# When the planned order of a DLRM tower kernel lets the transposes of a pair stand alone

## The chip, the cores and the metric

One core of one Trainium2 chip runs the kernel. The metric is device time in microseconds (us) of one execution; the median of 3 runs stands for the kernel.

## What is computed

For each of 2,048 rows of a batch, 32 embedding rows of 64 numbers are gathered from 32 tables. For every pair i < j of the 32 features there is a 64 x 64 matrix W, and z is the bilinear product of the two embeddings. The 496 values z and 16 dense values go through a small MLP.

```python
e = jnp.stack([tbl_0[ids[:, 0]], ..., tbl_31[ids[:, 31]]], axis=1)      # 2048 x 32 x 64
idx_i, idx_j = np.triu_indices(32, k=1)
left = jnp.einsum('bpd,pde->bpe', e[:, idx_i, :], W)
z = jnp.sum(left * e[:, idx_j, :], axis=-1)                             # 2048 x 496
h = jnp.concatenate([z, dense_ctx], axis=1)
h = jnp.maximum(h @ W_top1 + b_top1, 0.0)                               # 512 wide
h = jnp.maximum(h @ W_top2 + b_top2, 0.0)                               # 256 wide
y = h @ W_top3
```

All of it is float32.

## The kernel before

**Blocks.** The batch is cut into five blocks of 128, 384, 512, 512 and 512 rows (WIDE, L23). The 32 features form 16 pairs. Per block and pair, GpSimd (POOL) issues the indirect gathers (L648), 8 for a block of 512 rows. They land in `kept` for pairs 0 to 3, and otherwise in `raw`, which has four slots; a slot is filled again when its pair has been transposed (L634). The last four pairs of the last block go into the other `kept` buffer.

**Transposes of a pair.** TensorE (PE) transposes the gathered rows of a pair into the one PSUM bank `side`: one transpose of 128 x 128 for each 128 rows (`turn`, L691 to L711, L710). ScalarE copies the bank to `x` (`take_x`, L899). The bank `side` also serves the MLP pieces of the block before (`top`, L828), so each user waits until the copy of the one before is over (`side_free`, L677).

**Products.** A product is a step of the plan. There are three kinds. A near product (L733, L734) multiplies W by the transposed x of a pair, and VectorE multiplies the result by another pair (L1001). A cross product (L747, L748) has x as the stationary side and multiplies by the `kept` rows on VectorE (L1010); its sums over 64 elements are taken by ScalarE (L913) and in part by VectorE (L1042). A mirrored product, in the last block only (L760, L1025), is summed by halving on POOL (L660, L669), which starts only when all gathers have been issued. Results go through a ring of three double banks `left`, so PE can be three products ahead of VectorE. The last block has 124 steps, as have the two before it.

**Sums.** A burst (`burst`, L841) adds four near products up with 16 narrow matmuls into `z_sum` (L778). A buffer of seven slots holds near products that wait for it.

**The order.** All of PE's order, and with it that of the other engines, is written by a planner that runs before the kernel is built (`schedule`, L154 to L379). It keeps a clock of its own for each engine (`pe`, `dve`, `act`, `pool`) from costs written into it, and before each step it decides in a loop what PE does ahead of the step's product. `behind` (L301) is how far VectorE's clock is ahead of PE's, that is, how much work waits for VectorE. In order, the loop tries: sums, when the buffer is full or enough wait (L308), with the transposes of a pair ahead of them if these may come; the transposes of the fourth chunk of the block before (L312); an MLP piece (L321); and the transposes of a pair by themselves (L323). `may_turn` (L259) allows a pair if its rows have landed at least AHEAD = 3 on the planner's clock before, and, for a pair of the next block, if the `x` it overwrites is used up. Another loop (L285) forces transposes when no product can be issued without them. In `land` (L172) the planner counts the landing of pair g + 1 only after pair g has been transposed. Mirrored products may come once the last pair's landing is known and passed and pair 11 of the last block is transposed (L283), and they are spread over the steps from 32 on (MIRROR_FROM, L280).

`TURN_BY(t, i)` (L149) is a number of pairs: 16 for every block, in proportion to the step, and 2 more, with the step put 8 forward. At L323 transposes come by themselves only while fewer pairs than that have been transposed.

Of the kernel before, what the change touches and what calls it, by code (L numbers as in the profile page):

```python
# [17 lines left out]
PAIRS = F // 2  # L18
# [49 lines left out]
STEPS = [NEARS[t] + CROSSES[t] + (len(MIRRORS) if t == LAST else 0) for t in range(BLOCKS)]  # L68
# [76 lines left out]

    return ACT_SEGS if t < LAST else EARLY_SEGS if k < EARLY else LATE_SEGS


def TURN_BY(t, i):  # L149

    return PAIRS * (t + (i + 8) / STEPS[t]) + 2


def schedule():  # L154
# [6 lines left out]
    pool, pe, dve, act, side, kind = 4.0, 0.0, 0.0, 0.0, 0.0, None  # L161
    turned, landed, ready_x, left_done, act_done, folded = [], [], [], [], [], []
# [3 lines left out]
    def change(to):  # L166
        nonlocal pe, kind
        if kind != to:
            pe += {"x": 0.16, "z": 0.12}.get(to, 0.2)
        kind = to  # L170
# [13 lines left out]
    def take(wide):  # L184

        nonlocal act, side
        act = max(act, pe + 0.1) + 0.2 + wide / 1200
        side = act + 0.1

    def turn(where):  # L190
        nonlocal pe
        g = len(turned)
        jobs.setdefault(where, []).append(("turn", g))
        pe = max(pe, landed[g] + 0.1, side)
        change("x")
        pe += 0.112 * SUBS[g // PAIRS]
        take(WIDE[g // PAIRS])
        turned.append(pe)
        ready_x.append(act)
        if g + 1 < BLOCKS * PAIRS:  # L200
            land(g + 1)
# [9 lines left out]
    def sum_dve(where, most, until):  # L211
        nonlocal dve
        while for_dve:
            t, k = for_dve[0]
            cost = (64 * (SEGS - act_segs(t, k)) + 60) / 960
            if len(for_dve) <= most and dve + cost > until:
                break
            dve += cost
            dve_sums.setdefault(where, []).append(for_dve.pop(0))

    def sums(where):
        nonlocal pe, bursts
        t = max(v for v in range(BLOCKS) if NSTART[v] <= BURST * bursts)
        b = bursts - NSTART[t] // BURST
        if CHUNK_END[t][1] == 2 * b:

            sum_act(where, 0, sum(c >= (t, (8 - KEPT) * SUBS[t]) for c in [c[:2] for c in for_act]))
            sum_dve(where, sum(c >= (t, (8 - KEPT) * SUBS[t]) for c in for_dve), 0)
            pe += 0.9
        jobs.setdefault(where, []).append(("sums", (t, b)))  # L230
        pe = max(pe, near_done[BURST * bursts + 3] + 0.1)
        change("z")
        pe += 1.706 * WIDE[t] / BANK
        bursts += 1
        if 2 * b + 2 in CHUNK_END[t]:
            take(WIDE[t])

    land(0)
    for t in range(BLOCKS):
# [10 lines left out]
        def make(where):  # L250
            nonlocal pe
            o, h = todo.pop(0)
            jobs.setdefault(where, []).append(("piece", (t - 1, o, h)))
            pe = max(pe, side)
            change("top")
            pe += max(3.43 * WIDE[t - 1] / PARTS[t - 1] / BANK, 1.5) if o < MLPS - 1 else 0.43
            take(WIDE[t - 1] / PARTS[t - 1])

        def may_turn():  # L259
            g = len(turned)  # L260
            if g >= BLOCKS * PAIRS or g // PAIRS > t + 1 or pe < landed[g] + AHEAD:
                return False
            n = g % PAIRS
            return g // PAIRS == t or near > last_near[n] and len(here) > last.get(n, 0) + 3 \
                and (n < KEPT or far >= (n - KEPT + 1) * SUBS[t])

        for i in range(STEPS[t]):
# [26 lines left out]
            if t == LAST and i == STEPS[t] - 2:  # L294
                jobs.setdefault(where, []).append(("second", 0))
                change("x")
                pe = max(pe, folded[-1], side) + 0.45
                take(WIDE[t])

            while True:  # L300
                behind = dve - pe  # L301
                pending = NSTART[t] + near - BURST * bursts
                may_sum = pending >= BURST and near_done[BURST * bursts + 3] < pe + 0.3

                late = pending - 5 if may_sum and t else -9
                made = len(PIECES[t - 1]) - len(todo)
                slow = (i + 4) * (len(PIECES[t - 1]) + 0.5) / STEPS[t] - made if todo and crossed and side <= pe else -9
                if pending >= PSLOTS and can_near or late >= 0 and behind > 2.2 - 0.5 * late and late >= slow:  # L308
                    if may_turn() and side <= pe:
                        turn(where)  # L310
                    sums(where)
                elif not crossed and bursts >= NSTART[t] // BURST and side <= pe \  # L312
                        and len(act_done) >= CSTART[t] and act_done[CSTART[t] - 1] < pe:

                    sum_dve(where, sum(c[0] == t for c in for_dve), 0)
                    jobs.setdefault(where, []).append(("fourth", t - 1))
                    change("x")
                    pe += 0.112 * SUBS[t - 1]
                    take(WIDE[t - 1])
                    crossed = True  # L320
                elif slow > 0 and behind > 2.2 - 0.7 * slow or slow > 2:  # L321
                    make(where)
                elif may_turn() and side <= pe and behind > 1.5 and len(turned) < TURN_BY(t, i):  # L323
                    turn(where)
                else:
                    break
# [3 lines left out]
            if u >= RING and left_done[u - RING] + 0.1 > pe:  # L330
                pe = left_done[u - RING] + 0.2
# [8 lines left out]
            if what == "near":  # L340
# [5 lines left out]
                pe = max(pe, ready_x[t * PAIRS + (n if m is not None else 4 * n + 3)]) \  # L346
# [33 lines left out]


ORDER, JOBS, ACT_SUMS, DVE_SUMS, SUMMED_AHEAD = schedule()

NEAR_DONE = [[START[t] + ORDER[t].index(j) + 1 for j in range(NEARS[t])] for t in range(BLOCKS)]
# [751 lines left out]
```

## Time and profile before

| | us |
|---|---|
| median of 3 runs | 804.86 |
| lowest and highest run | 804.64, 805.55 |
| the profiled execution | 805.22 |
| its span, first to last instruction | 803.4 |
| TensorE busy | 764.6 |
| VectorE busy | 649.7 |
| ScalarE busy | 606.2 |
| GpSimd busy | 571.4 |

The span is one execution recorded instruction by instruction. Busy time is a union of instruction spans. The ends of matmuls are modelled, so the distance between the starts of two passes says more than the length of one: a float32 matmul shows as two passes, and a product of two matmuls as two passes each, with the two matmuls side by side.

### The profile page before, as it was taken

What the parts mean: (1) busy time and instruction counts of PE and PEld (TensorE: products, weight loads), DVE (VectorE), ACT (ScalarE), POOL (GpSimd) and SP (SyncE); (2) the same over time, 40 slices, a digit from 0 to 9 for tenths busy, and PEclk for the clock granted to TensorE, in tenths of its full rate; (3) what the DMA queues carried; (4) which work ended last, traced back from release to release, by engine and by line L of the source; (5) the groups of instructions that cost most, each with busy time, mean ns of one, the idle gap of its engine ahead of it and who ended that gap; (6) DMA issues with size and microseconds to landing.
All of it is one profiled execution on the core that took longest, in us unless ns stands there. A gap on an engine that the chain in (4) does not pass through costs nothing. (4 is left out here: it accounts for less than half of the span.)

```text
span 803.4 us, 16168 instructions
## 1 busy us (share of the span) xinstructions
PE 764.6 (95%) x4468; PEld 320.3 (40%) x4468; DVE 649.7 (81%) x769; ACT 606.2 (75%) x4620; POOL 571.4 (71%) x628
## 2 busy tenths in 40 slices
PE   2888899999999999999999999999999999999998
PEld 1455343444433333333334444444333444334333
DVE  1577688898887788889897888889889899999960
ACT  1467297789778787888876988788887686886982
POOL 6777777777777777777777777777677712999840
PEclk9999999999999999999999999999999999999999
DMA  4771211111222121111132121111132101000000
GB/s 131 217 247 29 53 47 29 45 28 28 48 54 53 28 54 28 28 27 27 28 81 53 27 54 27 28 28 28 24 74 62 28 8 27 0 2 1 21 9 1
DMA packets 27435, 36.45 MB, mean 45 GB/s; under 512 B 10608, under 2 KB 13856, under 8 KB 27344
## 3 DMA queue, kind: packets, MB, share of 16 engines
q0 software_dynamic: 16384, 16.81, 9.9%
q1 hardware_dynamic: 10672, 18.50, 7.8%
q8 instruction: 36, 0.59, 0.3%
q14 instruction: 55, 0.45, 0.2%
q10 hardware_dynamic: 288, 0.10, 0.1%
HBM read 26.97 MB, written 0.01 MB: 34 GB/s over the span
## 5 line engine op out<-in xcount | busy, mean ns | idle before, releaser
L913 ACT ACTIVATE cprods<-cprods 128x64 f32<-128x64 f32 x2236 | 535.3, 244 | 21.4 <-DVE cprods L1010 21.4
L913 ACT ACTIVATION_READ_ACCUMULATOR cprods<-cprods 128x1 f32 x2236 | 425.2, 190 | 0.0
L648 POOL DMA_INDIRECT raw<-in_tbl,idx x352 | 332.2, 944 | 111.2 <-issue 106.1
L1001 DVE TENSOR_TENSOR prods<-left,x 128x1024 f32<-128x1024 f32 (+2 forms) x328 | 312.5, 983 | 55.0 <-PE left L734 40.6
L1010 DVE TENSOR_TENSOR cprods<-left,kept 128x1024 f32<-128x1024 f32 x192 | 232.9, 1219 | 64.7 <-PE left L748 56.3
L733 PE MATMUL left<-x,w 64*128 64x512 f32 (+2 forms) x656 | 274.6, 523 | 9.1 <-DVE cprods L1010 6.4
L734 PE MATMUL left<-x,w 64*128 64x512 f32 (+2 forms) x656 | 275.0, 524 | 0.0
L747 PE MATMUL left<-w,x 64*128 64x512 f32 x384 | 206.2, 624 | 4.2 <-DVE cprods L1010 1.8
L748 PE MATMUL left<-w,x 64*128 64x512 f32 x384 | 206.6, 625 | 0.0
L648 POOL DMA_INDIRECT kept<-in_tbl,idx x160 | 151.1, 945 | 51.8 <-issue 48.2
L733 PEld LDWEIGHTS left<-x,w 64*128 64x128 f32 x656 | 108.0, 189 | 148.4 <-issue 76.2
L778 PE MATMUL z_sum<-prods,sel 128*32 128x512 f32 (+2 forms) x1392 | 136.6, 511 | 0.0
L734 PEld LDWEIGHTS left<-x,w 64*128 64x128 f32 x656 | 108.0, 189 | 0.0
L747 PEld LDWEIGHTS left<-w,x 64*128 64x128 f32 x384 | 62.4, 187 | 110.4 <-issue 55.9
L899 ACT COPY x<-side 128x512 f32<-128x512 f32 (+2 forms) x80 | 39.7, 496 | 74.4 <-PE side L710 71.8
L1042 DVE TENSOR_REDUCE cz<-cprods 128x4 f32<-128x256 f32 (+1 forms) x196 | 77.0, 428 | 0.2
L660 POOL TENSOR_TENSOR raw<-raw 128x1024 f32<-128x1024 f32 (+4 forms) x40 | 41.0, 1025 | 33.0 <-DVE raw L1025 30.5
L748 PEld LDWEIGHTS left<-w,x 64*128 64x128 f32 x384 | 62.4, 187 | 0.0
L778 PEld LDWEIGHTS z_sum<-prods,sel 128*32 128x32 f32 x1392 | 36.0, 110 | 61.5 <-issue 47.2
L812 PE MATMUL side<-z,w 128*128 128x256 f32 (+2 forms) x192 | 47.9, 393 | 0.0
L660 POOL TENSOR_TENSOR x<-x 128x1024 f32<-128x1024 f32 (+4 forms) x40 | 41.2, 1030 | 3.9 <-DVE x L1025 1.4
L812 PEld LDWEIGHTS side<-z,w 128*128 128x128 f32 x192 | 32.7, 190 | 23.4 <-issue 16.2
(47 smaller groups left out, 394.6 us busy)
## 6 DMA issues: line engine op xcount, KB each, us to landing
mixed<-x SPq DMA_DIRECT2D x48, 128.0 KB
raw<-in_tbl,idx POOLq DMA_INDIRECT x352
w<-in_w_pairs SPq DMA_DIRECT2D x5, 768.0 KB, 4.5
kept<-in_tbl,idx POOLq DMA_INDIRECT x160, 2.4
mixed<-x SPq DMA_DIRECT2D x16, 96.0 KB
w<-in_w_pairs SPq DMA_DIRECT2D x2, 640.0 KB, 5.7
w<-in_w_top SPq DMA_DIRECT2D x1, 1024.0 KB
w<-in_w_pairs SPq DMA_DIRECT2D x2, 448.0 KB, 3.5
```

What stands on the lines that cost most here:

```text
L648: pool.indirect_dma_start(rows, None, tables[2 * n + h], bass.IndirectOffsetOnAxis(ap=idx[:, i:i + 1], axis=0),).then_inc(landed, 16)
L660: nc.gpsimd.tensor_tensor(v[:, :, 0:n], v[:, :, 0:n], v[:, :, n:2 * n], ALU.add).then_inc(folded, 1)
L733: nc.tensor.matmul(left_bank(u, 0, wide), w[low, c:c + P], x_pair(t, m, low), start=True, stop=True)
L734: nc.tensor.matmul(left_bank(u, 1, wide), w[high, c:c + P], x_pair(t, m, high), start=True, stop=True).then_inc(left_ready, 1)
L747: nc.tensor.matmul(left_bank(u, 0, BANK), x[low, cols], w[low, c:c + KEPT_COLS], start=True, stop=True)
L748: nc.tensor.matmul(left_bank(u, 1, BANK), x[high, cols], w[high, c:c + KEPT_COLS], start=True, stop=True).then_inc(left_ready, 1)
L778: last = nc.tensor.matmul(z_sum[32 * g:32 * g + 32, 0:WIDE[t]], sel[:, 30 - 2 * s:62 - 2 * s], moving, start=(s == 0 and c < 2), stop=(r + ...
L812: return nc.tensor.matmul(bank, w1[:, c * H1 + j * P:c * H1 + (j + 1) * P], part(t, h, z_chunk(t, c)), start=(c == Z_ORDER[0]), stop=(c == ...
L913: last = nc.scalar.activation(one, one, ACT.Copy, accum_out=cz[:, c:c + 1])
L1001: nc.vector.tensor_tensor(prods_both(q, wide), left_both(u, wide), by, ALU.mult).then_inc(prods_ready, 1)
L1010: nc.vector.tensor_tensor(cprods_segs(q, 0, SEGS).rearrange("p (a n) -> p a n", a=2), left_both(u, BANK), by.rearrange("p (a n) -> p a n", ...
L1042: last = nc.vector.tensor_reduce(cz[:, cols[e]:cols[e] + more], cprods_segs(CSTART[t] + k, e, e + more).rearrange("p (a n) -> p a n", n=D) ...
```

## The change

The function TURN_BY goes. At L323 transposes of a pair by themselves no longer depend on the number of pairs that have been transposed, and they want more work waiting for VectorE, 1.8 in place of 1.5 on the planner's clock.

```diff
@@ -146,10 +146,6 @@
     return ACT_SEGS if t < LAST else EARLY_SEGS if k < EARLY else LATE_SEGS
 
 
-def TURN_BY(t, i):
-
-    return PAIRS * (t + (i + 8) / STEPS[t]) + 2
-
 
 def schedule():
 
@@ -320,7 +316,7 @@
                     crossed = True
                 elif slow > 0 and behind > 2.2 - 0.7 * slow or slow > 2:
                     make(where)
-                elif may_turn() and side <= pe and behind > 1.5 and len(turned) < TURN_BY(t, i):
+                elif may_turn() and side <= pe and behind > 1.8:
                     turn(where)
                 else:
                     break
```

## Rows read from the trace of the kernel before

**Rows 1.** The page: each engine's busy us (share of the span) and instructions.
```profile
span 803.4 us, 16168 instructions
...
PE 764.6 (95%) x4468; PEld 320.3 (40%) x4468; DVE 649.7 (81%) x769; ACT 606.2 (75%) x4620; POOL 571.4 (71%) x628
```

**Rows 2.** Busy time by stretch: stretch, length, engines (xcount), clock, DMA share, GB/s.
```profile
225.00:412.00 187.00, 184.81 (x973) 68.27 (x971) 159.81 (x173) 152.22 (x1165) 141.29 (x151) 1.00 0.17 39
412.00:597.00 185.00, 184.92 (x1000) 75.54 (x996) 155.66 (x170) 151.54 (x1155) 138.56 (x147) 1.00 0.17 39
597.00:680.00 83.00, 82.91 (x428) 34.70 (x424) 76.32 (x83) 61.22 (x463) 40.39 (x42) 1.00 0.15 36
680.00:773.00 93.00, 89.72 (x419) 33.97 (x418) 88.63 (x96) 78.69 (x633) 85.23 (x111) 1.00 0.03 7
```

**Rows 3.** Timeline of PE around a transpose group that comes alone.
```profile
232.74 0.59 PE L733 MATMUL left<-x,w 64*128 64x512 f32 x1
...
233.27 0.66 PE L710 MATMUL side<-ident,raw 128*128 128x128 f32 x4
233.85 0.69 PE L733 MATMUL left<-x,w 64*128 64x512 f32 x1
...
234.39 0.59 PE L733 MATMUL left<-x,w 64*128 64x512 f32 x1
```

**Rows 4.** Timeline of PE around a transpose group ahead of sums.
```profile
590.93 0.66 PE L710 MATMUL side<-ident,raw 128*128 128x128 f32 x4
591.52 1.92 PE L778 MATMUL z_sum<-prods,sel 128*32 128x512 f32 x16
593.37 0.69 PE L733 MATMUL left<-x,w 64*128 64x512 f32 x1
```

**Rows 5.** The same view of a burst of sums without a transpose group.
```profile
242.69 1.92 PE L778 MATMUL z_sum<-prods,sel 128*32 128x512 f32 x16
244.54 0.69 PE L747 MATMUL left<-w,x 64*128 64x512 f32 x1
```

**Rows 6.** Timeline of PE where a product starts late: the first of 20.
```profile
274.78 0.59 PE L733 MATMUL left<-x,w 64*128 64x512 f32 x1
...
275.21 0.59 PE L733 MATMUL left<-x,w 64*128 64x512 f32 x1
...
275.78 0.69 PE L733 MATMUL left<-x,w 64*128 64x512 f32 x1
```

**Rows 7.** The same view, the last of the 20.
```profile
588.83 0.66 PE L747 MATMUL left<-w,x 64*128 64x512 f32 x1
```

**Rows 8.** Groups: line, engine, op, tiles, xcount | busy, mean ns | idle before.
```profile
L1010 DVE TENSOR_TENSOR cprods<-left,kept 128x1024 f32<-128x1024 f32 x192 | 232.9, 1219 | 64.7 <-PE left L748 56.3 <-ACT cprods L913 7.1 <-issue 0.3
...
L1042 DVE TENSOR_REDUCE cz<-cprods 128x4 f32<-128x256 f32 (+1 forms) x196 | 77.0, 428 | 0.2
...
L899 ACT COPY x<-side 128x512 f32<-128x512 f32 (+2 forms) x80 | 39.7, 496 | 74.4 <-PE side L710 71.8 <-issue 2.0
```

**Rows 9.** Timeline of POOL: last gather, first and last of 16 foldings.
```profile
645.84 0.94 POOL L648 DMA_INDIRECT kept<-in_tbl,idx  x1 [0.30 <-issue]
677.26 5.40 POOL L660 TENSOR_TENSOR raw<-raw 128x1024 f32<-128x1024 f32 x5 [30.48 <-DVE raw L1025]
...
772.40 0.39 POOL L669 TENSOR_TENSOR cz<-x 128x16 f32<-128x16 f32 x2
```

**Rows 10.** Timeline of PE: last two transpose groups, first mirrored products.
```profile
669.97 0.66 PE L710 MATMUL side<-ident,kept 128*128 128x128 f32 x4
...
673.38 3.94 PE L760 MATMUL left<-w,x 64*128 64x512 f32 x16
...
696.25 0.66 PE L710 MATMUL side<-ident,kept 128*128 128x128 f32 x4
```

**Rows 11.** Timeline of PE: the transposes of the mirrored sums.
```profile
772.94 0.63 PE L796 MATMUL side<-ident,cz 128*128 128x128 f32 x4 [0.43 <-POOL cz L669]
```

**Rows 12.** Who waited for whom: us in total, times, longest.
```profile
POOL raw L648 <- PE side L710: 4.5, 5, 2.1
```

## The prediction

> **What bounds the kernel now.** I read the page first. TensorE (PE) is busy for 764.6 of 803.4 us, VectorE (DVE) for 649.7 [rows 1]. The table by stretch then shows where each is the limit. From 225 to 597 us, blocks 2 and 3, PE is busy for 369.7 of 372 us while VectorE leaves 56 us unused. From 597 to 680 us, the first half of block 4, VectorE leaves 6.7 us; from 680 to 773 us, with the mirrored products, only 4.4 of 93 us [rows 2]. PE is still called busy there, though a part of that are waits, since the ends of matmuls are modelled. So PE limits blocks 2 and 3, both engines are close in early block 4, and VectorE limits its second half.
>
> The timeline of PE tells what PE's time is made of. Passes of one kind start 0.43 us apart [rows 6], two passes to a product; VectorE needs about 1.22 us for a cross product and 0.43 for its part of the sums [rows 8]. So VectorE falls behind in a run of products and catches up in bursts, MLP pieces and transposes.
>
> **What really changes.** The deleted bound matters more than the threshold. Followed through with the kernel's own arithmetic, the plan before never takes the branch at L323: from block 1 on, len(turned) is above TURN_BY whenever the rest of the condition holds. All 80 transpose groups come either in the loop at L285, because nothing else could run (25 of them), or ahead of sums at L309 (55). At the planner's state after each step, the new condition (more than 1.8 behind, rows landed for 3 on its clock, side bank free) first holds in block 1 at step 90, about 200 us in; up to there the two plans are identical. From there on it holds at 3 separate places in block 1, 9 in block 2, 12 in block 3 and 6 in block 4 (states within two steps counted once). These numbers are the planner's, not times. They say where a group would leave the sums and stand alone; one that does lowers the backlog, so some later openings vanish. I take 20 of the 24 in blocks 1 to 3, and 5 in block 4.
>
> **Price of standing alone.** Alone, the group lasts 0.58 us; the last pass before it takes 0.53 instead of 0.43 us, and the first after it 0.54. That is 0.58 + 0.10 + 0.11 = 0.79 us [rows 3, 6]. Ahead of a burst it lasts 0.59, and the burst's 1.85 us to the next product [rows 4] are those of a burst without it [rows 5]. So standing alone costs 0.20 us more: 20 x 0.20 = 4.0 us in blocks 1 to 3. Bounds are 12 and 24 groups, 2.4 and 4.8 us.
>
> By the rule in the Trainium skill, "TensorE: Matmul & The Clock Gate", Part 2, step 5, the drain of one matmul overlaps the fill of the next, so a change of kind would be free, and the sum would go without these 4.0 us. The trace does not agree: 0.53 against 0.43 us at the same clock. It stands below as a rival of small chance.
>
> **What it gives back there.** The extra pause falls where VectorE has work waiting, so it can replace a wait of PE. Such waits are few: between 260 and 597 us there are 20 places inside a run of products where a pass starts over 0.12 us late, from 0.57 instead of 0.43 at 275.78 us to the one at 588.83, 0.67 us after the pass before, 3.3 us together [rows 6, 7]. I take 2.2 of the 3.3 us, two thirds: openings and waits are about as many, 24 and 20, but will not always lie in the same run of products. Bounds are 0 and 3.3. A group that comes earlier also frees its raw slot earlier, but POOL waited for that only 4.5 us in all, 5 times [rows 12], and pairs have landed long before they are turned in blocks 3 and 4, so this is worth nothing: the reserve of landed pairs covers it. VectorE's smaller idle time in blocks 2 and 3 is worth nothing either while PE is the limit. The copies on ScalarE (L899) move with the groups, and with them SP's transfers into mixed (L570); ScalarE's 25% of idle time [rows 1] hides that, and the planner keeps PE from the side bank until the copy is over in its numbers. If that cover fails, the next group or piece waits up to one copy, 0.50 us [rows 8]; I take none. Sum to 597 us: 4.0 - 2.2 = +1.8 us.
>
> **Block 4.** Here the order of the work changes too. Mirrored products need the last gathers issued in the plan, and the planner counts those as landed only after group 14 is placed (L284). Before, that group is at step 46, 669.97 us, and the mirrored products begin at 673.38 us in a row of four [rows 10], although the last gather was issued at 645.84 us; POOL stands idle for 30.5 us and then folds almost without a break from 677.26 to 772.8 us [rows 9]. With the groups caught up with the landing, group 14 can come near step 34 and mirrored products near step 36, some 15 us earlier.
> - Two gains follow. Near products that ran too early now give way to mirrored ones, so about one burst (1.85 + 0.2 us) moves from the stretch where PE is short to the one where PE waits for VectorE; I take all of these 2.05 us, since PE's part before 680 us is full. And the folding no longer ends last: 0.43 us at 772.94 [rows 11]. Together -2.5 us. The bounds: nothing, and 6.7 us, all that VectorE leaves unused before 680 [rows 2].
> - Two costs: five groups alone, 5 x 0.20 = 1.0 us, and the last group (696.25 us [rows 10]), hidden behind VectorE now, moves to where PE is short, 0.6 us. Together +1.6 us, bounds 0 and 2.0.
>
> **Sum.** +1.8 - 2.5 + 1.6 = +0.9 us, against the profiled execution of 805.22 us (span 803.4 us and 1.8 us around it): 806.1 us. That execution is 0.36 us above the median of 804.86, so on the median's footing the forecast is **805.8 us**. A measurement of this kernel can tell about 0.2% (1.6 us) from no change, so this is a change too small to be measured.
>
> **Rivals.**
> - **The pauses are paid in full.** The waits of PE sit in other runs than the new pauses, or return one run later. Then 24 x 0.20 = 4.8 us in blocks 1 to 3, 1.6 us in block 4, no relief: +6.4, 811.3 us; with the gain of block 4 it is +3.9, 808.8 us. For it: PE waits total only 3.3 us over 337 us, and VectorE has 56 us to spare in blocks 2 and 3 [rows 2]. Against: the pauses are placed exactly where the backlog is largest. It decides once less than 1.5 of the 3.3 us of waits go: 4.0 - 1.5 - 2.5 + 1.6 = 1.6. With milder cases of the same kind, everything over +1.6 us: 0.35.
> - **The last block gains more.** VectorE's idle time before 680 us is halved and the folding is out of the way: 3.4 + 0.4 = 3.8 us; all 3.3 us of waits vanish, and 15 groups stand alone: 3.0 + 1.6 - 3.3 - 3.8 = -2.5, 802.4 us. For it: POOL idles for 30.5 us and then works without a break. Against: VectorE is 95% busy after 680 us [rows 2], so most of the room is before it. With milder cases: 0.26.
> - **A change of kind is free.** The 0.10 us at each end would be waits that happened to fall there: +0.9 without the 25 x 0.20 = 5.0 us is -4.1, 800.8 us. Against: the same 0.5 us stand at both ends of the group [rows 3]. Chance 0.02.
> - **The change does nothing**: excluded as far as the openings are real; the plans differ from step 90 of block 1. That only a few groups move and the time stays at 804.9 us is possible, 0.05, and part of the 0.37 below.
>
> **Numbers.** No measurable change 0.37 (the forecast), slower 0.35, faster 0.28 (0.26 for the last block, 0.02 for the free change of kind). The likeliest case alone spans 803.3 to 806.5. To hold 8 in 10 the range goes down to the free change of kind and up to halfway between the two sums of the first rival: 800.8 to 810.0.
>
> **What would show it.** PE's first difference lies near 200 us. After that, transpose groups with products on both sides: some 20 to 25 from there to 680 us where before there are 6. Bursts start with transposes far less often. Block 3 lasts 0.5 to 1.5 us longer. The first mirrored product comes near 655 to 660 us, POOL's pause shrinks from 30.5 to about 15 us, and the transposes at L796 wait for nobody. I am wrong if block 3 is shorter or over 2 us longer, if the mirrored products still start near 673 us, or if VectorE's idle time in block 4 grows.

## The result: 0.5% faster, and the profile after

The changed kernel takes 800.37 us (median of 5 runs, 800.12 to 802.33), the kernel before 804.98 (804.64 to 805.58). The ratio is 0.9946, with a 95% interval of 0.9934 to 0.9957: 4.6 us less. The forecast was 805.8 us, no measurable change, with a range from 800.8.

The page of the changed kernel, to be read beside [rows 1]:

```profile
span 798.8 us, 16168 instructions
...
PE 757.2 (95%) x4468; PEld 321.0 (40%) x4468; DVE 650.5 (81%) x769; ACT 606.0 (76%) x4620; POOL 573.0 (72%) x628
```

The engines do the same work; PE's busy time is 7.4 us shorter, though no matmul was taken away. What it counted before and does not now are mostly waits, and some 1.6 us of a lower clock near 93 us (below). The table of busy time by stretch, to be read beside [rows 2]:

```profile
225.00:412.00 187.00, 184.24 (x991) 69.86 (x987) 162.47 (x175) 154.13 (x1184) 141.30 (x150) 1.00 0.18 40
412.00:597.00 185.00, 185.00 (x1008) 77.05 (x1004) 157.67 (x171) 153.40 (x1163) 139.88 (x149) 1.00 0.17 38
597.00:680.00 83.00, 81.65 (x408) 34.55 (x408) 76.73 (x85) 65.74 (x501) 56.01 (x62) 1.00 0.12 30
680.00:773.00 93.00, 89.43 (x432) 33.58 (x429) 87.87 (x95) 74.99 (x606) 68.93 (x90) 1.00 0.06 13
```

Over equal stretches VectorE gets more done in blocks 2 and 3: 162.5 and 157.7 us, against 159.8 and 155.7. Where the time comes from shows when the same product is looked up in both kernels. VectorE's timeline holds all 572 products; number 201 (the first of block 2) and number 449 (the first of block 4) are, before:

```profile
227.88 1.23 DVE L1001 TENSOR_TENSOR prods<-left,x 128x1024 f32<-128x1024 f32 x1
```

```profile
601.99 1.22 DVE L1001 TENSOR_TENSOR prods<-left,x 128x1024 f32<-128x1024 f32 x1
```

and in the changed kernel:

```profile
227.10 2.35 DVE L997 TENSOR_TENSOR prods<-left,x 128x1024 f32<-128x1024 f32 x2
```

```profile
596.43 2.35 DVE L997 TENSOR_TENSOR prods<-left,x 128x1024 f32<-128x1024 f32 x2
```

Between them lie 374.1 us before and 369.3 after: blocks 2 and 3 give 4.8 us. From product 449 to the end of the span it is 201.4 and 202.4 us, so block 4 gives nothing. The changed kernel is also 0.8 us ahead at product 201, and that is not the plan's doing. In the profile of the kernel before, the granted clock of PE is at 0.50 of full, the lower of its two levels, from 93.00 to 96.41 us, beginning 0.8 us after a wait of 2.16 us for gathered rows; the changed kernel waits 2.23 us at the same place of the same plan and keeps the full clock. The same burst of sums takes 2.66 us at the lower level and 1.50 at full:

```profile
93.00:96.41 3.41, 3.41 (x20) 0.50 0.13 23
```

```profile
94.00 2.66 PE L778 MATMUL z_sum<-prods,sel 128*32 128x384 f32 x16
```

```profile
92.73 1.50 PE L774 MATMUL z_sum<-prods,sel 128*32 128x384 f32 x16
```

Three other profiles of the changed order (the experiments with block 4 without lone groups, with earlier mirrored products, and with a lighter VectorE) have the lower level there too, and are 0 to 1 us behind the kernel before at product 201. None of this reaches the end, since soon after PE has to wait for rows in both kernels, at the transposes of the tenth pair of block 2, the 42nd group of the kernel, which start at nearly the same time:

```profile
266.88 0.66 PE L710 MATMUL side<-ident,raw 128*128 128x128 f32 x4 [0.96 <-DMA raw<-in_tbl,idx]
```

```profile
266.43 0.66 PE L706 MATMUL side<-ident,raw 128*128 128x128 f32 x4 [2.72 <-DMA raw<-in_tbl,idx]
```

The gain is what follows. From group 42 to product 449 it is 335.1 us before and 330.0 after, 5.1 us less. This stretch repeats closely: 335.2 us in a second profile with the order of before, and 330.0 in two more with the changed one, all at the full clock. Together with 0.45 us at group 42 and the 1.0 us lost afterwards it makes up the 4.6.

What went away shows in PE's timeline. Before, near 343 us, a run of products that ends in transposes and sums:

```profile
342.88 0.59 PE L733 MATMUL left<-x,w 64*128 64x512 f32 x1
...
343.52 0.66 PE L747 MATMUL left<-w,x 64*128 64x512 f32 x1
...
344.03 0.59 PE L747 MATMUL left<-w,x 64*128 64x512 f32 x1
...
344.65 0.67 PE L733 MATMUL left<-x,w 64*128 64x512 f32 x1
...
345.16 0.59 PE L733 MATMUL left<-x,w 64*128 64x512 f32 x1
...
345.71 0.66 PE L710 MATMUL side<-ident,kept 128*128 128x128 f32 x4
346.30 1.06 PE L778 MATMUL z_sum<-prods,sel 128*32 128x512 f32 x8
```

The passes start 0.64, 0.51, 0.62 and 0.51 us apart instead of 0.43. PE is three products ahead and waits for VectorE, twice, and after each wait the next pass is late too, by 0.08. The product at 343.52 us is number 277 and needs the banks of number 274, which VectorE works on until 343.38 us; number 278 starts at 344.65, and VectorE ends number 275 at 344.51:

```profile
342.16 1.22 DVE L1010 TENSOR_TENSOR cprods<-left,kept 128x1024 f32<-128x1024 f32 x1
343.29 2.35 DVE L1001 TENSOR_TENSOR prods<-left,x 128x1024 f32<-128x1024 f32 x2
```

In the changed kernel, near the same time:

```profile
342.53 0.59 PE L743 MATMUL left<-w,x 64*128 64x512 f32 x1
...
343.09 0.66 PE L706 MATMUL side<-ident,kept 128*128 128x128 f32 x4
343.68 0.69 PE L729 MATMUL left<-x,w 64*128 64x512 f32 x1
...
344.21 0.59 PE L729 MATMUL left<-x,w 64*128 64x512 f32 x1
...
344.64 0.59 PE L743 MATMUL left<-w,x 64*128 64x512 f32 x1
...
345.07 0.59 PE L743 MATMUL left<-w,x 64*128 64x512 f32 x1
...
345.50 0.59 PE L729 MATMUL left<-x,w 64*128 64x512 f32 x1
...
345.93 0.59 PE L729 MATMUL left<-x,w 64*128 64x512 f32 x1
...
346.45 1.06 PE L774 MATMUL z_sum<-prods,sel 128*32 128x512 f32 x8
```

The group of transposes comes three products ahead of the sums. From 344.21 us on every pass starts 0.43 us after the last. Counting all passes inside runs of products in blocks 2 and 3 that start more than 0.05 us late, apart from the second pass of a run, there are 84 before, 10.1 us together, and 16 after, 1.7 us. One wait is too long to be put among them: 1.10 us at 254.66 us, in the kernel before and not in the changed one, which costs nothing, since PE waits for rows at group 42 anyway. About half of the 84 are first passes of a product, which wait; the others are the passes right behind a wait. With the long one there are 44 waits: 22 of them end 0.05 or 0.06 us after VectorE has ended the product three before, 13 more within 0.35 us of it, and nine later, for something else.

Lone groups are 15 more in blocks 1 to 3 (plan: 9, 13 and 5, against 6, 6 and 0) and 3 more in block 4. The first difference of the plans is the one foretold, at step 90 of block 1.

Block 4, beside [rows 9] to [rows 11]. PE's timeline and POOL's:

```profile
652.44 0.66 PE L706 MATMUL side<-ident,kept 128*128 128x128 f32 x4
...
654.09 0.66 PE L706 MATMUL side<-ident,kept 128*128 128x128 f32 x4
654.67 1.99 PE L756 MATMUL left<-w,x 64*128 64x512 f32 x8
```

```profile
644.28 0.95 POOL L644 DMA_INDIRECT kept<-in_tbl,idx  x1 [0.30 <-issue]
659.03 3.71 POOL L656 TENSOR_TENSOR raw<-raw 128x1024 f32<-128x1024 f32 x2 [13.81 <-DVE raw L1021]
```

```profile
766.84 0.63 PE L792 MATMUL side<-ident,cz 128*128 128x128 f32 x4 [1.52 <-POOL cz L665]
```

The last two groups stand at 652.44 and 654.09 us, the mirrored products begin at 654.67 instead of 673.38, and POOL pauses for 13.8 us, not 30.5. All this is as foretold in kind (655 to 660 us and about 15 us). But PE waits 1.52 us for POOL's folding at L792, more than the 0.43 before.

### The profile page after: what moved, and what is told of

Its sections match the earlier page's. It is cut to its first block and busy times, and to the rows that moved or that the text cites. A ratio compares the mean times of both kernels' runs of the same rounds, so it can differ in the third digit from the quotient of the medians.

```text
span 798.8 us, 16168 instructions
## 1 busy us (share of the span) xinstructions
PE 757.2 (95%) x4468; PEld 321.0 (40%) x4468; DVE 650.5 (81%) x769; ACT 606.0 (76%) x4620; POOL 573.0 (72%) x628
## 5 line engine op out<-in xcount | busy, mean ns | idle before, releaser
L743 PE MATMUL left<-w,x 64*128 64x512 f32 x384 | 203.9, 616 | 3.3 <-DVE cprods L1006 2.1
L744 PE MATMUL left<-w,x 64*128 64x512 f32 x384 | 204.2, 617 | 0.0
L743 PEld LDWEIGHTS left<-w,x 64*128 64x128 f32 x384 | 63.4, 186 | 100.8 <-issue 56.9
L744 PEld LDWEIGHTS left<-w,x 64*128 64x128 f32 x384 | 63.4, 186 | 0.0
```

The source lines that it names most:

```text
L743: nc.tensor.matmul(left_bank(u, 0, BANK), x[low, cols], w[low, c:c + KEPT_COLS], start=True, stop=True)
L744: nc.tensor.matmul(left_bank(u, 1, BANK), x[high, cols], w[high, c:c + KEPT_COLS], start=True, stop=True).then_inc(left_ready, 1)
```

## The experiments

Ratios are to the kernel before on the same chip in the same hour, with 95% intervals; its median lay between 804.5 and 805.4 us.

### The threshold

Theory: a lone group costs 0.2 us of PE and pays only where PE is about to wait for VectorE. Rival: what helps is that the groups come early, or the details of the plan. The edit, in the changed kernel, with 1.5, 1.0 and 2.1, and later 1.6, 1.7 and 1.9:

```diff
-                elif may_turn() and side <= pe and behind > 1.8:
+                elif may_turn() and side <= pe and behind > 1.5:
```

> The changed kernel with the threshold of before: lone transpose groups at 1.5 instead of 1.8. Lone groups in blocks 1 to 4 by its plan: 11, 15, 14, 6 (changed kernel: 9, 13, 5, 3; before: 6, 6, 0, 0). Theory (the gain of the change is PE's waits for VectorE inside runs of products, late passes of 10.1 us in blocks 2 and 3 before and 1.7 us in the changed kernel): there is hardly any wait left to remove, so the 12 lone groups more in blocks 1 to 3 cost 0.2 us each: 801.5 to 802.8 us, and late passes in blocks 2 and 3 at 0.3 to 1.7 us. Rival (what helps is that groups come early): faster than the changed kernel, 798 to 800.

> The same with the threshold at 1.0: lone groups 10, 15, 17, 16, 5 in blocks 0 to 4. Theory: late passes near zero in blocks 2 and 3, and 22 lone groups more than in the changed kernel in blocks 0 to 3, 4.4 us, less at most 1.7 us: 803 to 805 us. Rival (early groups help): at or below 800.

> The same with the threshold at 2.1, so a lone group comes only when PE is about to wait: lone groups 6, 9, 2, 2 in blocks 1 to 4. Theory: 11 lone groups fewer than in the changed kernel save 2.0 us, but a part of the waits comes back; with 5 lone groups more than before in blocks 2 and 3 out of 12, some 5/12 of the 8.4 us go: 3.5 us less wait than before, 4.9 more than in the changed kernel: 802.5 to 804 us. Rival (the number of lone groups does not matter, the planner's balance does): within 0.8 us of the changed kernel.

> The changed kernel with the threshold at 1.6: lone groups in blocks 1 to 4: 11, 12, 8, 4 (changed kernel 9, 13, 5, 3). Theory (waits removed less 0.2 us for each lone group; best where a group comes just before PE would wait): 4 lone groups more in blocks 1 to 3, and a part of the late passes back as with 1.5: 801 to 802 us. Rival (the time hangs on details of each plan, not on the threshold): outside 800.3 to 802.5.

> The same with the threshold at 1.7: lone groups 9, 14, 7, 4. Theory: 3 lone groups more, late passes in blocks 2 and 3 as few as in the changed kernel (1.7 us): 800.4 to 801.4 us. Rival: outside that by over 0.8 us.

> The same with the threshold at 1.9: lone groups 6, 11, 6, 2; the same plan comes with any threshold from 1.83 to 2.06. Theory: 4 lone groups fewer in blocks 1 and 2, a few late passes more: 800.0 to 801.5 us; late passes of blocks 2 and 3 between 1.7 and 4 us. Rival: outside that by over 0.8 us, or late passes as many as before.

| threshold | lone groups, blocks 1 to 4 | late passes, blocks 2 and 3 | group 42 to product 449, us | us | ratio (95%) |
|---|---|---|---|---|---|
| before | 6, 6, 0, 0 | 84, 10.1 us | 335.1 | | 1 |
| 1.0 | 15, 17, 16, 5 | 49, 5.8 us | 343.6 | 813.55 | 1.0112 (1.0096 to 1.0127) |
| 1.5 | 11, 15, 14, 6 | 29, 3.6 us | 334.2 | 803.16 | 0.9980 (0.9970 to 0.9989) |
| 1.6 | 11, 12, 8, 4 | 34, 3.9 us | 332.2 | 801.37 | 0.9959 (0.9946 to 0.9972) |
| 1.7 | 9, 14, 7, 4 | 34, 3.8 us | 331.1 | 800.40 | 0.9942 (0.9929 to 0.9955) |
| 1.8 | 9, 13, 5, 3 | 16, 1.7 us | 330.0 | 800.37 | 0.9946 (0.9934 to 0.9957) |
| 1.9 | 6, 11, 6, 2 | 34, 3.9 us | 332.0 | 804.44 | 0.9988 (0.9976 to 1.0000) |
| 2.1 | 6, 9, 2, 2 | 62, 7.6 us | 334.2 | 804.13 | 0.9995 (0.9986 to 1.0004) |

Early is not better: 1.5 and 1.0 bring more groups sooner and are slower. Nor is later. The late passes are fewest at 1.8 and come back on both sides. With a low threshold, as I read it, a group is spent where little work waits, and the next has not landed when PE does run into VectorE; no run shows this by itself.

The stretch from group 42 to product 449 tests the theory best. Its two terms, the late passes gone and 0.2 us for each lone group more in blocks 2 and 3, come by the table to -1.9 us for 1.5, -3.4 for 1.6, -3.3 for 1.7, -6.0 for 1.8, -4.0 for 1.9 and -1.5 for 2.1. Measured against 335.1 it is -0.9, -2.9, -4.0, -5.1, -3.1 and -0.9: the best and the two worst come out right, those between change places, and no case is off by more than 0.9 us.

Several things did not come as expected. 1.5 is 0.4 us and 2.1 is 0.1 us above their ranges. The late passes of 1.5 and 1.7 were to be 1.7 us at most and are 3.6 and 3.8 us; those of 1.0 were to be near zero and are 5.8 us. 1.7 is as fast as 1.8 all the same: it is 1.0 us behind in the stretch and makes it up in block 4. 1.0 is 8.5 us above its range, and the two terms, +1.1 us, do not explain its +8.5 in the stretch. It is 2.8 us behind the changed kernel near 235 us: PE waits 2.09 us there until the transposes at 232.18 us can start, and its granted clock is at the lower level from 232.17 to 235.58. And it loses over 4 us around the end of block 3, where it is 8.2 us behind at product 441 and 12.7 at product 453, having used up its near products too early (four cross products stand in a row). The plan as a whole has gone bad. Last, 1.9 kept 0.6 us where 3.5 to 5 were expected, so that by its total the rival, the details of the plan, was right. That called for an experiment of its own (below).

### The new condition in some blocks only

Two kernels, each with one of these lines in place of the changed kernel's condition:

```diff
-                elif may_turn() and side <= pe and behind > 1.8:
+                elif may_turn() and side <= pe and behind > 1.8 and t < LAST:
```

```diff
-                elif may_turn() and side <= pe and behind > 1.8:
+                elif may_turn() and side <= pe and behind > 1.8 and t == LAST:
```

> The changed kernel, but lone groups at this branch only in blocks 0 to 3; block 4 takes its groups ahead of sums. Theory (block 4 is 1.6 us longer in the changed kernel because the order of its products changed, with five near products left at its end and the mirrored sums late by 1.7 us, and not because of its three lone groups): blocks 0 to 3 as in the changed kernel, block 4 still within 1 us of the changed kernel's 175.5 us, 799.5 to 801 us. Rival (the lone groups of block 4 cost it): 1.5 us less, below 799.2.

> The kernel before up to the end of block 3, and the new condition at L323 in block 4 only: 5 lone groups there, mirrored products from step 35 in place of 47. Theory (block 4 gains nothing by the change): 804.0 to 805.5 us. Rival (my prediction: one burst moves behind VectorE and the folding no longer ends last): 802.5 to 803.5 us.

Blocks 0 to 3 only: 800.37 us, ratio 0.9946 (0.9932 to 0.9959), the changed kernel's time. Blocks 2 and 3 take 368.2 us, block 4 (from product 449 to VectorE's last product) 175.1: the theory holds, the lone groups of block 4 cost nothing that can be measured. Block 4 only: 803.93 us against 805.36, ratio 0.9985 (0.9976 to 0.9994). That is 1.2 us less by the ratio, between what the two theories expected and next to the -0.9 of my sum for block 4; in its profile product 449 to the end takes 200.5 us against 201.4. So block 4 has a small gain by itself, but it does not add to that of blocks 2 and 3.

### A lighter VectorE

Late passes could also be PE's own. If they are waits for VectorE, a lighter VectorE must end them, and with them the worth of the change. In both kernels, the near and cross products of blocks 2 to 4 (near from the eighth of block 2 on) cover three quarters of their columns; the last quarter of each result is left out. The order is untouched. The edit for near products is shown; that for cross products is alike.

```diff
-                nc.vector.tensor_tensor(prods_both(q, wide), left_both(u, wide), by, ALU.mult).then_inc(prods_ready, 1)
+                few = wide if q < NSTART[2] + PSLOTS else wide * 3 // 4
+                nc.vector.tensor_tensor(prods_both(q, wide)[:, :, 0:few], left_both(u, wide)[:, :, 0:few],
+                                        by[:, :, 0:few], ALU.mult).then_inc(prods_ready, 1)
```

> The kernel before with a lighter VectorE: from block 2 on its near and cross products cover only three quarters of their columns (the rest of the result holds what the buffer held), about 0.93 us in place of 1.22; the order of all engines is as before. Theory (PE's waits for VectorE are what the change removes): the late passes inside runs of blocks 2 and 3, 10.1 us before, fall below 1 us, and the blocks 2 and 3 take 9 to 11 us less; with some of block 4's waits gone as well, 788 to 794 us. Rival (the waits seen inside runs are PE's own: switching between near and cross products): blocks 2 and 3 keep their length within 2 us.

> The changed kernel with the same lighter VectorE. Theory: without waits the changed order has nothing to win and pays for its lone groups: 12 more in blocks 2 and 3 at 0.2 us, 2.4 us; with the 3 of block 1 and 3 of block 4 it is 1.5 to 3.5 us slower than the light kernel before. Rival (the order itself is better, by earlier transposes, another mix of products or fewer waits for landed rows): still 3 us or more faster than the light kernel before.

Groups of instructions between 230 and 597 us, VectorE's cross products in the kernel before and with the light VectorE:

```profile
L1010 DVE TENSOR_TENSOR cprods<-left,kept 128x1024 f32<-128x1024 f32 x94 | 114.4, 1219 | 39.4 <-PE left L748 36.9 <-ACT cprods L913 2.4
```

```profile
L1013 DVE TENSOR_TENSOR cprods<-left,kept 128x768 f32<-128x768 f32 x96 | 91.4, 954 | 74.8 <-PE left L748 68.8 <-ACT cprods L913 5.4
```

A product takes 0.95 us in place of 1.22. The light kernel before takes 794.79 us (0.9868, 0.9853 to 0.9883), just above the range expected; the late passes of blocks 2 and 3 fall from 84 to 22 (2.2 us), not quite below 1 us, and the blocks take 366.4 us in place of 374.1, 7.7 less where 9 to 11 were expected. So most late passes are waits for VectorE: 7.9 of 10.1 us went, and 7.7 us of time with them.

The light changed kernel takes 793.96 us (0.9860, 0.9845 to 0.9875). In blocks 2 and 3 the theory holds: 367.0 us against 366.4, the lead of 4.8 us is gone. From group 42 to product 449 it is 328.8 us against 327.3: the changed order is 1.5 us longer, where it was 5.1 us shorter. Over the whole kernel it fails: instead of 1.5 to 3.5 us slower it is the same or 0.8 us faster, because its block 4 is 2.1 us shorter (169.1 against 171.2) and its tail 0.7. With a light VectorE the earlier mirrored products of block 4 do pay.

### The end of block 4

The kernel with 1.9 is some 4 us ahead of before around product 550, and ends 0.6 us ahead by its median. PE's timeline near its end:

```profile
765.64 0.59 PE L729 MATMUL left<-x,w 64*128 64x512 f32 x1
...
768.59 0.63 PE L792 MATMUL side<-ident,cz 128*128 128x128 f32 x4 [2.36 <-POOL cz L665]
769.15 0.69 PE L729 MATMUL left<-x,w 64*128 64x512 f32 x1
...
770.21 3.56 PE L774 MATMUL z_sum<-prods,sel 128*32 128x512 f32 x16
```

PE stands still for 2.36 us, since the transposes at L792 need POOL's last folding. That one follows directly on the last but one, which began 10.0 us after the folding before it, its products having come 4.04 us late. And there is a second loss behind the wait. The burst at 770.21 us takes 3.56 us where others of its kind take 1.92, because the granted clock is at the lower level:

```profile
770.16:773.57 3.41, 3.41 (x18) 0.60 (x16) 1.55 (x2) 3.41 (x30) 0.00 (x0) 0.50 0.01 2
```

The columns after the length are the busy times of PE, its weight loads, VectorE, ScalarE and GpSimd, then the clock. The edit paces the mirrored products to end 6 steps sooner, alone in the plan of block 4:

```diff
-                mirror_by = max(0, len(MIRRORS) * rest)
+                mirror_by = max(0, len(MIRRORS) * (i - MIRROR_FROM) / (STEPS[t] - 14 - MIRROR_FROM))
```

> The changed kernel with the mirrored products of block 4 paced to end 6 steps sooner (last one at step 108 in place of 115). Theory: in the changed kernel the last folding ends 1.7 us after PE could have used it (PE waits 1.69 us at L792); sooner mirrored products take that wait away, 798.8 to 799.8 us. Rival (VectorE, 95% busy there, is what ends last, so the wait only moves): within 0.5 us of the changed kernel's 800.4.

> The threshold at 1.9 with the mirrored products of block 4 paced to end 6 steps sooner (last at step 108 instead of 114). Up to the end of block 3 it is the kernel with 1.9 alone, which was 3.3 us ahead of before there, and 4.4 ahead at product 550, but ended only 0.6 us ahead, PE waiting 2.36 us for POOL's folding at L792. Theory (the waits inside runs went there too, and the last folding takes the gain back): 800.5 to 802 us, and no wait at L792. Rival (the loss at the end is VectorE's, its wait would only move): 803.5 us or more.

> The threshold at 1.7 with the same earlier mirrored products. With 1.7 alone there was no wait at the end (800.4 us). Theory: nothing to gain at L792, 799.6 to 800.6 us. Rival (sooner mirrored products also save waits inside runs in block 4): below 799.5 us, faster than all kernels so far.

With 1.9 it gives 801.29 us, ratio 0.9954 (0.9940 to 0.9967) against 0.9988 without it: 3.2 us, as expected. At L792 nothing waits, the clock stays at 1.00 and the burst takes its 1.92 us:

```profile
767.03 0.66 PE L792 MATMUL side<-ident,cz 128*128 128x128 f32 x4
767.62 1.92 PE L774 MATMUL z_sum<-prods,sel 128*32 128x512 f32 x16
```

So the end of block 4 took back what 1.9 had won, but the wait is only half of it. The transposes at L792 come 1.6 us sooner, and the rest of the kernel, from them to the end of the span, takes 32.0 us instead of 33.6, which is the clock. The clock also goes with the spread of the kernel with 1.9, 801.2 to 805.8 us in 12 runs: the three with a mean granted clock of 1.00 take 801.2 to 802.4 us, the nine with 0.993 to 0.997 take 803.9 to 805.8. At 1.00 the kernel before takes 804.2 to 804.5 us in the same hour, so at the full clock 1.9 is 2 to 3 us faster than before, and its row in the table understates it. The changed kernel's runs, at 0.998 and 0.999, take 800.1 to 802.3. That each fall of the clock follows the wait at L792 is seen in the one profile; for the other eight runs it is a guess.

In the changed kernel (800.46 us, 0.9938, 0.9925 to 0.9952) and with 1.7 (800.64 us, 0.9940, 0.9926 to 0.9953) the same edit gives nothing that can be measured, though the 1.52 us wait of the changed kernel is gone: product 449 to the end takes 201.7 us instead of 202.4, and a part of the wait returns inside the runs of products. The changed kernel's wait of 1.52 us is not followed by a lower clock. For the changed kernel the rival was right, for 1.9 the theory, with the clock as a part that neither had named. How far VectorE is behind at that point probably also decides what a wait for POOL costs; no run shows that by itself.

No kernel tried that computes the whole result is measurably faster than the changed one.

## Why the prediction was wrong

- **What changes in the plan**: right. L323 never fired before; the first lone group comes at step 90 of block 1. I took 25 lone groups more, the plan has 18: openings vanish after each use more often than I allowed.
- **Price of standing alone, 0.20 us**: right. For blocks 1 to 3 it is 15 x 0.20 = 3.0 us instead of 4.0. Between 230 and 597 us PE has 77 runs of products instead of 65, 12 more for 12 lone groups more, and the second pass of a run starts 0.53 us after the first in 76 of the 77.
- **What it gives back, 2.2 of 3.3 us**: this is the step that failed, and the term was mis-sized at its source. I counted passes over 0.12 us late between 260 and 597 us and found 20 (together they are nearer 3.6 us than 3.3). That bound leaves out the late pass after each wait (the 0.08 us at 344.03 and 345.16) and the shortest waits. With 0.05 us as the bound and blocks 2 and 3 whole, there are 84 and 10.1 us. Of these 8.4 went, two and a half times the upper bound of the term. I had also let the sum of PE's parts go unchecked against its time.
- With what was measured, the stretch from group 42 to product 449 comes to -7.9 us of late passes, 14 runs of products more at 0.20 = +2.8, one group more placed in it +0.6, one product more +0.9 and 12 of the sums' matmuls fewer -1.4 (those two are a matter of where the stretch is cut): -5.0 us. Measured is -5.1.
- **A change of kind is free**, the rival that the prediction sets beside the rule of the Trainium skill, "TensorE: Matmul & The Clock Gate", Part 2, step 5, would have given 800.8 us. That this is near the measured 800.4 is luck. The rows do not bear it out: runs still begin and end with 0.1 us more, as at 343.68 and 345.93 in the changed kernel (0.53 and 0.52 us to the next start), and the time came from waits of VectorE.
- **Block 4, -2.5 + 1.6 = -0.9 us**: right in the order of things (earlier groups, mirrored products 19 us earlier), and -1.2 by itself when only block 4 is changed. Wrong in one detail: the folding does end last in the changed kernel, and PE waits 1.52 us for it. Together with blocks 2 and 3 the block loses 1.0 us instead.
- **The rivals**: the first, pauses paid in full, is excluded by the 8.4 us of waits gone; the second had the right side, and all waits vanish in it, but its weight lay on block 4. What I named as proof against me came true: block 3 is shorter (186.3 against 188.4 us).

## What to carry over

Where one engine runs ahead of another by a fixed ring, work that does not need the other engine can be used to let it catch up: in this kernel it was worth most alone, even at the cost of a change of kind, when the backlog was large but the ring not yet full. A threshold so high that PE was already about to wait (2.1) removed only 2.5 of 10.1 us of late passes. Count small waits before pricing them at nothing: here 84 of some 0.12 us each were the largest term, in an engine that the page shows as 95% busy. To compare two plans, start at a point where both wait for the same thing: from such a point a stretch of 330 us repeated within 0.1 us. And a gain in the middle of a plan can be taken back at its end, so look at the last wait of the kernel, and at the clock behind it, before judging such a change by its total.

## What the runs showed of the hardware

A pass of PE that has waited for VectorE makes the next pass late as well: 0.54 us instead of 0.43 after 275.78 us, 0.51 after 343.52 and after 344.65. The same 0.1 us stands at the second pass of nearly every run of products after transposes, sums or MLP pieces (62 of 65 between 230 and 597 us before), while a change between near and cross products inside a run costs nothing when PE doesn't wait (0.43 us from 344.21 to 344.64 us in the changed kernel). What causes it was not tried.

A wait of PE of 2.1 to 2.4 us was followed by a stretch at the lower clock in some cases and not in others: yes behind 2.16 us in the kernel before (93.00 us) and behind 2.36 us in the kernel with 1.9 (770.16 us), no behind 2.23 us at the same place in the changed kernel, nor behind its 2.72 us at 266.43. So two executions of one plan can differ by over 1.5 us in such a place (products 91 to 101 take 17.9 us before and 16.3 after, in the same order), and a kernel's runs are to be compared with their granted clocks beside them.
